# Re-staging the hand-over from the recurrence to the expert layer: W_in products in other banks, a raw ring of eight, masks and weight splits in another order

## The diff under test

- The xh products of slab 2 go to banks u and r, which the gates used, and wait for the last gates' readings and no longer for slab 0's sums; slab 2's and the own slab's amplitude sums go to banks a and b.
- The raw ring has eight slots for six. The load queue sends the last four mask chunks behind raw chunks 8 to 11, and no longer ahead of all of them.
- TensorE: masks 2 and 3 run before their completions; the output bias comes ahead of masks 4 and 5; the four idle products before `out_mm(0)` go; masks 6 and 7 come behind `out_mm(1)`, and their completions ahead of `x2_turn`.
- ScalarE: more high parts ahead of the masks' second readings; masks 6 and 7 between the two halves of `scaled_outputs`; their second readings ahead of `x2_copy`; the first gate/up high parts behind it.
- GpSimd: three splits earlier, the two others behind `xn2_ready`.
- VectorE: `chunk_scale` moves from ahead of `x2_low` to behind `hidden(0)`.

```diff
-NRAW = 6
+NRAW = 8
...
-        xh_ps, xt_ps = [(bank_a, bank_b), (bank_g[:, :], bank_d[:, :])], bank_yy
+        xt_ps = bank_yy
+        xh_ps = [(bank_a, bank_b), (bank_g[:, :], bank_d[:, :]), (bank_u[:, :], bank_r[:, :]), (bank_g[:, :], bank_d[:, :])]
-        amp_ps = (ga_ps, gx_ps)
+        amp_ps = (ga_ps[:, :], gx_ps[:, :], bank_a, bank_b)
...
-        LATER = range(ENDS[0], ENDS[0] + NRAW)
+        LATER = range(ENDS[0], ENDS[0] + 6)
...
                 if n == NRAW:
-                    for j in range(NMASK, len(mask_chunks)):
+                    for j in range(NMASK, 3 * NMASK):
+                        load_mask_chunk(j)
+                if n == ENDS["down0"] + 2:
+                    for j in range(3 * NMASK, len(mask_chunks)):
                         load_mask_chunk(j)
...
-                wait(pe, slab_done, i - 1)
+                if i == 2:
+                    pe.wait_ge(th_ready, SLABS)
+                    pe.wait_ge(tg_ready, SLABS)
+                else:
+                    wait(pe, slab_done, i - 1)
...
-                pe.wait_ge((th_ready, tg_ready)[q], i + 2 - q)
+                if i < 2:
+                    pe.wait_ge((th_ready, tg_ready)[q], i + 2 - q)
+                else:
+                    pe.wait_ge(slab_done, 1)
...
             hidden_rows(3)
-            for n in (0, 2):
+            for n in (0, 1):
                 mask_rest_mm(n)
-                mask_rest_mm(n + 1)
-                mask_mm(n + 2)
-                mask_mm(n + 3)
-            for n in (4, 5):
+            for n in (2, 3):
+                mask_mm(n)
+            for n in (2, 3):
                 mask_rest_mm(n)
             pe.wait_ge(later_in, 16 * 6)
             out_bias()
-            stay_busy(4)
+            for n in (4, 5):
+                mask_mm(n)
             out_mm(0)
+            for n in (4, 5):
+                mask_rest_mm(n)
+            out_mm(1)
             for n in (6, 7):
                 mask_mm(n)
-            out_mm(1)
-            for k, ready in enumerate((rs2_ready, scaled_out)):
-                pe.wait_ge(ready, 2)
-                stay_busy(8 - 4 * k)
-            x2_turn()
+            pe.wait_ge(rs2_ready, 2)
+            stay_busy(8)
             for n in (6, 7):
                 mask_rest_mm(n)
+            pe.wait_ge(scaled_out, 2)
+            stay_busy(4)
+            x2_turn()
             router_mm()
...
                 residual(b)
                 ln2(b)
-            for n in SPLIT_AT[OWN]:
-                chunk_scale(n)
             x2_low()
             top_k_start()
             top_k_end()
             hidden(0, SW[0], 0, shared_bank(0, 1))
+            for n in SPLIT_AT[OWN]:
+                chunk_scale(n)
             soft_start()
...
             highs_of(SPLIT_AT[0][2:])
-            highs_of(SPLIT_AT[1][:2])
+            highs_of(SPLIT_AT[1])
+            highs_of(SPLIT_AT[2][:1])
             for n in range(2):
                 mask_rests(n)
-            for n in (2, 4):
+            for n in (2, 3):
                 mask_highs(n)
-                mask_highs(n + 1)
+            for n in (2, 3):
                 mask_rests(n)
-                mask_rests(n + 1)
-                if n == 2:
-                    halves_of(SPLIT_AT[0])
-            highs_of(SPLIT_AT[1][2:])
-            highs_of(SPLIT_AT[2])
+            halves_of(SPLIT_AT[0])
+            for n in (4, 5):
+                mask_highs(n)
+            highs_of(SPLIT_AT[2][1:])
+            for n in (4, 5):
+                mask_rests(n)
+            scaled_outputs(0)
             for n in (6, 7):
                 mask_highs(n)
-            for b in range(2):
-                scaled_outputs(b)
-            highs_of(SPLIT_AT[OWN][:2])
+            scaled_outputs(1)
             set_of("natural_log_exp_and_others")
+            for n in (6, 7):
+                mask_rests(n)
             x2_copy()
             x2_high()
             for k in range(KH):
                 x2_scaled(k)
-            for n in (6, 7):
-                mask_rests(n)
+            highs_of(SPLIT_AT[OWN][:2])
             highs_of(SPLIT_AT[OWN][2:-2])
             router_exp()
...
-            for n in (*SPLIT_AT[0], *SPLIT_AT[1][:2]):
+            for n in (*SPLIT_AT[0], *SPLIT_AT[1], SPLIT_AT[2][0]):
                 chunk_low(n)
             pool.wait_ge(hi_ready, 2)
-            for n in SPLIT_AT[1][2:]:
-                chunk_low(n)
             for b in range(2):
                 rstd(1, mv2, rs2, 2 * b, 2, var2, rs2_ready, b + 1)
                 sum_rstd(b)
-            for n in SPLIT_AT[2]:
+            pool.wait_ge(xn2_ready, 2)
+            for n in SPLIT_AT[2][1:]:
                 chunk_low(n)
```

More of the change, by code:

```diff
@@ L470, in hidden_rows @@
                     pe.wait_ge(w_in_in, 16)
-                wait(pe, slab_done, i - 1)
+                if i == 2:
[3 more added lines that the diff above has]
+                    wait(pe, slab_done, i - 1)
                 for m in range(2):
                     for k in range(KH):
-                        last = mm(xh_ps[i % 2][m], w_in[:, k, m * P:(m + 1) * P], xt[i % 2][:, k, :], k == 0, k == KH - 1)
+                        last = mm(xh_ps[i][m], w_in[:, k, m * P:(m + 1) * P], xt[i % 2][:, k, :], k == 0, k == KH - 1)
                 last.then_inc(xh_full, 1)
@@ L481, in amp_sum @@
                     pe.wait_ge(diag_ready, 1)
-                pe.wait_ge((th_ready, tg_ready)[q], i + 2 - q)
+                if i < 2:
+                    pe.wait_ge((th_ready, tg_ready)[q], i + 2 - q)
+                else:
+                    pe.wait_ge(slab_done, 1)
                 pe.wait_ge(mod_log, i + 1)
                 pe.wait_ge(logs_ready, i + 1)
-                mm(amp_ps[q][:, :], quarter, modulus[q], True, False)
-                last = mm(amp_ps[q][:, :], less_half, tanh_a[q], False, i == OWN)
+                mm(amp_ps[i], quarter, modulus[q], True, False)
+                last = mm(amp_ps[i], less_half, tanh_a[q], False, i == OWN)
                 if i < OWN:
                     pe.wait_ge(sums_ready, i + 1)
-                    last = mm(amp_ps[q][:, :], decays, gate_sum[q][:, 0:TOK], False, True)
+                    last = mm(amp_ps[i], decays, gate_sum[q][:, 0:TOK], False, True)
                 last.then_inc(amp_full, 1)
@@ L979, in summed @@
             def summed(i, part, factor, k, rest):
-                return stt(out=rest, in0=xh_ps[i % 2][part], scalar=b_in[:, part:part + 1], in1=factor, op0=ALU.add, op1=ALU.mult,
+                return stt(out=rest, in0=xh_ps[i][part], scalar=b_in[:, part:part + 1], in1=factor, op0=ALU.add, op1=ALU.mult,
                            accum_out=acc[:, i, k:k + 1])
@@ L1001, in times @@
                 def times(out, part, factor):
-                    return stt(out=out, in0=xh_ps[OWN % 2][part], scalar=b_in[:, part:part + 1], in1=factor,
+                    return stt(out=out, in0=xh_ps[OWN][part], scalar=b_in[:, part:part + 1], in1=factor,
                                op0=ALU.add, op1=ALU.mult)
@@ L1396, in amplitude @@
                 bias = log_root[:, 0:1] if i == OWN else bias_e[:, i:i + 1]
-                fn(amp[i % 2], amp_ps[i % 2][:, :], ACT.Exp, bias=bias).then_inc(amp_ready, 1)
+                fn(amp[i % 2], amp_ps[i], ACT.Exp, bias=bias).then_inc(amp_ready, 1)
             def radius():
```

## What the kernel has to compute

```python
x = x + _layernorm(_L0_attn_ref(_layernorm(x), ...))     # gated complex recurrence
x = x + _layernorm(_L0_ffn_ref(_layernorm(x), ...))      # routed experts with low-rank parts

# recurrence, per token and channel
xh = x @ W_in + b_in
gate_x = sigmoid(block_diag(xh, W_gx, b_gx)); gate_a = sigmoid(block_diag(xh, W_ga, b_ga))
log_a = complex(-8.0 * gate_a * softplus(a_real), a_imag * gate_a)
h = scan(exp(log_a), sqrt(1 - exp(2 * log_a)) * complex(xr, xi) * gate_x)
out = concat(h.real, h.imag) @ W_out + b_out

# expert layer: 8 experts, each weighted by a softmax over its 8 slots
topk_w, topk_idx = top_k(softmax(x @ gate_weight.T), 6)
xe = x + w @ muW.T                                       # "mask" products: W @ muW
fused(x, W, qa, qb, scale) = x @ W.T + scale * mix(x @ qa, qb, w)
y = sum_f scalar_f * fused(silu(fused(xe, gW, ...)) * fused(xe, uW, ...), dW, ...)
sh = silu(x @ sh_gate_W.T) * (x @ sh_up_W.T) @ sh_down_W.T
```

## Where the time went without the edit

| | before |
|---|---|
| median of three runs | 250.95 us |
| profiled execution | 248.27 us |
| its span on the slowest core | 246.5 us |
| PE busy, share of the span | 211.3 us, 86% |
| ACT busy | 137.8 us, 56% |
| DVE busy | 135.2 us, 55% |
| POOL busy | 95.7 us, 39% |
| chain that ended last | PE 56%, DVE 14%, ACT 12%, POOL 6%, DMA 5%, issue 4% |

### Profiler output for the unedited kernel

One profiled execution on the slowest core, in us unless ns is written; L12 is line 12 of the kernel. 1 busy time (PEld: TensorE's weight loads), 2 busy tenths in 40 slices (PEclk: granted clock), 3 DMA queues, 4 the chain that ended last, 5 costly groups with the idle time before them and its releaser, 6 DMA issues.

```text
span 246.5 us, 2996 instructions; the slowest of 8 cores (245.1 to 246.5 us)
## 1 busy us (share of the span) xinstructions
PE 211.3 (86%) x993; PEld 131.3 (53%) x993; DVE 135.2 (55%) x339; ACT 137.8 (56%) x242; POOL 95.7 (39%) x106
## 2 busy tenths in 40 slices
PE   7899969925982889796998999999999999999970
PEld 2544414422430636544564767685768576956760
DVE  1579787999979993573867226411440143023254
ACT  2528899899789473358785754527533743121110
POOL 5113030000001601490765665987559744423211
PEclk9979999985798697978599999999999999999996
DMA  5879200050000389103241067413170300000002
GB/s 138 264 242 241 78 3 1 0 160 0 0 0 1 74 179 262 41 21 95 61 111 54 3 143 213 112 29 101 47 181 0 101 0 3 0 0 0 3 0 85
DMA packets 13777, 18.76 MB, mean 76 GB/s; under 512 B 2241, under 2 KB 10050, under 8 KB 13762
## 3 DMA queue, kind: packets, MB, share of 16 engines
q1 hardware_dynamic: 13042, 18.44, 27.8%
q10 hardware_dynamic: 720, 0.13, 0.3%
HBM read 18.04 MB, written 0.52 MB: 75 GB/s over the span
## 4 chain that ended last, share of the span: by engine, by line
PE 56%; DVE 14%; ACT 12%; POOL 6%; DMA 5%; issue 4%; SPq 0%; DVEq 0%; ACTq 0%
PE bank_yy L406 16%; PE bank_u L406 12%; PE bank_ab L406 11%; PE bank_g L406 9%; ACT acts L1325 6%; PE bank_d L406 5%; POOL hid_lo L1692 2%; DMA late<-in_x 2%; PE bank_r L406 2%; ACT late L1325 2%; DMA late<-in_w_gu 2%; DMA raw<-in_s_qb 2%; ACT L1329 2%; DVE bn L859 1%; DVE tmp L1150 1%
## 5 line engine op out<-in xcount | busy, mean ns | idle before, releaser
L1692 POOL TENSOR_TENSOR hid_lo<-tmp,hid_hi 128x512 fp32r<-128x512 f32 (+1 forms) x15 | 20.4, 1371 | 27.8 <-ACT hid_hi L1325 27.7
L1142 DVE TENSOR_TENSOR tmp<-tmp,bank_r 128x512 f32<-128x512 f32 (+1 forms) x12 | 8.2, 686 | 36.4 <-ACT tmp L1325 28.7
L1325 ACT ACTIVATE hid_hi<-tmp 128x512 fp32r<-128x512 f32 (+1 forms) x15 | 9.3, 632 | 26.7 <-DVE tmp L1150 26.7
L1692 POOL TENSOR_TENSOR raw<-raw,gu_hi 128x512 f32<-128x512 f32 (+1 forms) x16 | 19.5, 1238 | 7.5 <-DVE x_lo L1069 6.1
L1692 POOL TENSOR_TENSOR raw<-raw,sgu_hi 128x352 f32<-128x352 f32 x4 | 3.9, 1008 | 44.0 <-DVE extra L976 44.0
L1325 ACT ACTIVATE acts<-acts 128x512 f32<-128x512 f32 x32 | 18.7, 618 | 2.6 <-DVE acts L934 1.2
L406 PE MATMUL bank_yy<-late 128*64 128x256 f32 (+2 forms) x96 | 13.0, 344 | 5.5 <-ACT mask_main L1325 4.8
L1329 ACT ACT_TABLE_LOAD x12 | 15.4, 1283 | 3.4 <-issue 3.2
L406 PE MATMUL bank_u<-idle_w 128*128 128x512 f16 x41 | 13.9, 501 | 3.5 <-POOL rs L1692 2.2
L406 PE MATMUL bank_ab<-late,w_in 128*128 128x512 f32 x16 | 10.2, 795 | 7.7 <-DVE acts L980 7.7
L1692 POOL TENSOR_TENSOR var_eps<-mv,powers 128x4 f32<-128x4 f32 (+1 forms) x8 | 2.3, 288 | 34.1 <-DVE mv L863 34.1
(11 more groups left out here) (359 smaller groups left out, 658.2 us busy)
## 6 DMA issues: line engine op xcount, KB each, us to landing
late<-in_w_gu SPq DMA_DIRECT2D x8, 256.0 KB, 3.8
raw<-in_w_gu SPq DMA_DIRECT2D x8, 256.0 KB, 3.2
late<-in_w_gu SPq DMA_DIRECT2D x8, 224.0 KB, 4.2
raw<-in_w_gu SPq DMA_DIRECT2D x8, 224.0 KB, 3.5
late<-in_x SPq DMA_DIRECT2D x3, 512.0 KB, 7.6
raw<-in_w_down SPq DMA_DIRECT2D x4, 256.0 KB, 4.3
raw<-in_w_qb SPq DMA_DIRECT2D x4, 224.0 KB, 3.0
raw<-in_s_qb SPq DMA_DIRECT2D x4, 224.0 KB, 4.0
```

The lines of the kernel that those rows point to most:

```text
L1142: tt(t[0:m, :], t[0:m, :], bank_r[0:m, :], ALU.mult).then_inc(srep_taken, 1)
L1325: return nc.scalar.activation(out, src, f, **kw)
L1692: return nc.gpsimd.tensor_tensor(out, a, b_, op)
```

## Timing with the edit

Faster: a run takes 2.9% less time than it did.

| | before | after |
|---|---|---|
| profiled execution | 248.27 us | 242.50 us |
| its span on the slowest core | 246.5 us | 240.7 us |
| all executions timed together | 249.81, 249.91, 250.95, 256.92 us | 242.50, 243.06, 250.36, 252.76 us |
| ratio | | 0.971, 95% interval 0.9649 to 0.9771 |

The changed kernel is faster by 2.9%, about 7.2 us.

A forecast was written before the change was run, and what follows sets the result against it. The prediction took TensorE's order and one late transfer as the bound, while VectorE's hidden state waits. It summed 3.6 + 1.0 - 1.0 + 2.0 + 0.2 to 5.8 us, giving 245.2 us, range 242.3 to 248.8.

The forecast's parts named there:

- The masks and idle products leave the path: TensorE ahead of the second W_out product: four idle products (1.07 us) and masks 6 and 7 (2.54 us) leave, gaining 3.6 us.
- the output bias goes into a wait: TensorE near the W_out products: the output bias moves into the wait for mask chunks, worth about 1 us more.
- the banks: W_in products in other banks remove ScalarE's 1.03 us wait, shortening VectorE's chain to the hidden state; 0.2 us counted.
- ScalarE gives 1 us back, by reading masks 6 and 7 early: ScalarE reads masks 6 and 7 before scaling the output's second half and completes them before copying x2; 1 us charged.
- The scaling of qb no longer holds `x2_low`: VectorE before the first shared product: scale chunk comes early with eight ring slots, about 3 us, about 2 kept at router's exponential.
- two more high parts on ScalarE: ScalarE ahead of the router's exponential: two more high parts (1.1 us) stand there, so about 2 of 3 us remain.
- Nothing behind the router takes it back: After the router: nothing there should take back the summed gain of 5.8 us.
- its way to 252 us: Late mask chunks hold ScalarE and TensorE falls to low clock for the shared block: about 252 us; no separate chance given.

## Afterwards

### Why the gain came, and came larger than forecast

The forecast was 245.2 us, 5.8 us less than before; measured were about 7.2 us less. The direction and the main mechanism were right: the second W_out product stood in TensorE's order behind work that nobody needed yet. The main cause of the outcome is this new order around the W_out products. Positions below are in us behind VectorE's last copy of x on the same core, the median of the cores. Measured so, the end came 6.7 us earlier than before. With the order of TensorE, ScalarE, GpSimd and the load queue put back and everything else of the change kept, 5.3 of these 6.7 us were gone, and VectorE's statistics of the second W_out product moved from 57.56 to 62.87, where the kernel before has 62.83. Putting masks 6 and 7 alone behind the W_out products in the old kernel (with ScalarE's reading of them moved too) gave 0.991 of its time and 2.7 us at the end; putting them alone back in the changed kernel cost 3.2 us there. The other pieces of the order (the bias, the idle products, the masks' completions) were not taken apart.

Step by step:

- **The masks and idle products leave the path (forecast 3.6 us), and the output bias goes into a wait (1 us).** Sum forecast with the banks: 4.8 us at the second W_out product; measured 5.27. The direction was right: the second product's input was complete at 94.21 and TensorE started it at 101.20 in the old kernel (the forecast named 90.65, which is the first half's), and now TensorE starts it as soon as its input is there. But the sum was mis-sized in two ways. It let the first W_out product keep its old length, which was that of the half clock: it took 3.52 us at a granted clock of 0.50, and 1.97 at 1.00 after the change, 1.5 us that the forecast left out. The Trainium skill's page "TensorE: Matmul & The Clock Gate", Part 1, "The HAM clock gate", has two levels of 1.2 and 2.4 GHz set by recent activity; the levels agree with these rows. And it took VectorE's hidden state as unchanged, while it came 0.88 us later. What stood in front at the fall of the clock in the old kernel were eight bias products of one row and four idle ones; which of the moved pieces keeps the clock up was not isolated. Nor is it kept up for certain. In the changed kernel the clock fell behind the bias products on one core of eight, so that masks 4 and 5 took 4.28 us for 2.61 and W_out came about 1.4 us later; in the three variants that differed from it only in `qb`'s place, in the banks or behind the router, this happened on six of 18 cores.
- **The hidden state's delay.** GpSimd's first split of pair 0's down weights now runs while VectorE combines the own slab's inputs. Before, that subtraction took 0.69 us beside no GpSimd work; now it takes 1.68, starting 0.13 us behind the split. The first two rows are the timeline after, the third the same subtraction before:

```profile
85.96 1.26 POOL L1708 TENSOR_TENSOR down_lo<-raw,down_hi 128x512 fp32r<-128x512 f32 x1
86.09 1.68 DVE L1025 TENSOR_TENSOR late<-late 128x512 f32<-128x512 f32 x1
```

```profile
85.00 0.69 DVE L1011 TENSOR_TENSOR late<-late 128x512 f32<-128x512 f32 x1
```

  With GpSimd's old order back, among the rest, the hidden state is at 53.56 us behind the copy and the subtraction at 0.69 again; in the changed kernel and in the four others with the early split it lies at 54.55 to 55.04. The Trainium skill's page "SBUF — State Buffer", under "Who interferes with whom", says that a VectorE instruction with two SBUF inputs contends with a GpSimd instruction that reads SBUF, and that the order of issue decides which of two contending instructions is blocked; the trace agrees, VectorE's instruction being the later one and 0.99 us longer beside a split of 1.26 us. Since the W_out products now wait for VectorE, this delay is on the path.
- **ScalarE gives 1 us back, by reading masks 6 and 7 early.** This step failed, and it is the largest miss of the sum. From the W_out statistics to VectorE's low part of x2 (`x2_low`) the changed kernel takes 9.48 us, and the kernel with the old order but no wait for the scale chunk 9.26: 0.2 us. Even these are not ScalarE's. The first piece of the stretch, up to VectorE's use of GpSimd's layer norm factors, takes 2.77 us for 2.13 with the old order, because GpSimd is still at the first half when the second statistics come; the piece behind it, in which most of ScalarE's new order lies, takes 6.54 us on most cores for 7.00 to 7.27 with the old order. The forecast charged ScalarE, and the queue was at GpSimd.
- **The scaling of qb no longer holds `x2_low` (3 us), of which 2 stay at the router's exponential.** Right in size: the gain grows from 5.27 us at W_out to 8.60 at `x2_low` and falls to 7.32 at the router, 3.3 and then 2.0. The reason given was that eight ring slots bring the scale chunk early, and this was not so. With eight slots but GpSimd's old order the chunk was still issued near 109 us; with GpSimd's early split as well it was issued near 95, and in the kernel before near 111. Either this early load or the late place in VectorE's order is enough by itself: with the late place alone `x2_low` waited for ScalarE only, and with the scaling put back ahead of `x2_low` in the changed kernel the ratio was 0.9744 (0.9696 to 0.9792), against 0.971. The loss of 1.3 us on the way to the router was forecast from two more high parts on ScalarE. It is ScalarE's work that sets the time there, but not its new order: the stretch from `x2_low` to the router is 2.56 us in the kernel before, 3.83 in the changed one and 4.28 with the old order back.
- **The banks are worth 0.2 us.** With them put back the hidden state came at 54.66 us and the end at 199.09; with them at 54.55 and 199.15. Nothing that lasts.
- **Nothing behind the router takes it back.** This step failed, by a little. The gain is 7.86 us at the softmax, 7.07 at pair 0 and 6.68 at the end. The shared block's first part now ends before the top-k does, and on the slowest core TensorE was busy only 0.44 of the 3 us from 114 to 117 and its clock fell to 0.50. The prediction had named such a fall for the shared block, together with a late ScalarE, as its way to 252 us. It came on five of eight cores; on four of them the stretch from softmax to pair 0 took 26.64 to 26.68 us, on the fifth, with a shorter fall, 26.00, and on the three at the full clock 25.8, which is also what it took before. Ten idle products in that gap held the clock at 1.00 and brought it to 25.8 on all cores, with 0.66 us at the end; then VectorE's softmax chain paced the block. The 0.4 us lost behind pair 0 were not traced to a cause.

Together, at the median core: 5.3 for W_out and 3.3 for `x2_low`, less 1.3 on the way to the router and 0.6 behind it, where the half clock costs 0.8, make 6.7 us. The forecast by the same steps was 4.8, then 1.0 up to the router, then nothing; measured were 5.3, 2.0 and -0.6. So about 1 us of the larger gain is the charge for ScalarE that did not come due, and 0.5 is W_out. The whole kernels differ by 7.2 us, and 6.7 lies within the interval of the ratio.

### What to carry to other kernels

When two in-order engines meet, look in the trace for the time at which a product's inputs were complete, and compare it with its start: what stands between the two in the engine's own order is the most that a swap can be worth (here 7.0 us, of which 5.3 came). The next engine in line takes its share as soon as the first is out of the way. Price a block behind such a swap at the clock it will get, not at the one it had: a block that took 3.5 us at 0.50 takes 2.0 at 1.00, and a new wait elsewhere can cost the clock in its turn. Once the late engine has been put right, side work of its neighbours, here a GpSimd split beside a VectorE subtraction, lies on the path.

### What the runs showed of the hardware that was not expected

- In the kernel before, the granted clock went from 1.00 to 0.50 between 94 and 98 us although TensorE shows as busy 2.00 of each 2 us from 92 on, and 1.51 to 2.00 in the stretches from 88. The busy share did not announce the fall.
- With masks 6 and 7 put back ahead of the second W_out product, their 24 products took 4.17 us behind a DMA wait of 3.09 us on one core, at a granted clock that fell to 0.50, and take 2.61 at the full clock. So that wait cost its own length and 1.56 us more.
- In the changed kernel the eight cores of one execution did not agree on where the clock falls: four ran at 0.50 from 117 to 120 us, one at 0.61 and three at 1.00, with the same program.
- With the same order and size of transfers, the wait for the mask chunks in front of masks 6 and 7, put back as above, was between 0 and 3.09 us over the eight cores of one execution.
